# A last stage with shared buffers and turned sums, and an encoder whose first input pieces are split between the first weight pieces

**Profile.** One profiled execution on the slowest core, in us unless ns is written; L12 is line 12 of the kernel. 1 busy time (PEld: TensorE's weight loads), 2 busy tenths in 40 slices (PEclk: granted clock), 3 DMA queues, 4 the chain that ended last, 5 costly groups with the idle time before them and its releaser, 6 DMA issues. The chain is left out here.

```text
span 3219.1 us, 39106 instructions
## 1 busy us (share of the span) xinstructions
PE 3000.2 (93%) x15288; PEld 2465.6 (77%) x15288; DVE 1320.9 (41%) x1857; ACT 1054.7 (33%) x1482; POOL 1019.0 (32%) x480
## 2 busy tenths in 40 slices
PE   7999999998999999999799999699999789998687
PEld 5787788877877788888588888588888667776565
DVE  1104343201111433320255665534334239999732
ACT  2112233212111322221233332323333237776532
POOL 3444444443444444444333333123222140000000
PEclk9999999999999999999899999899999899999788
DMA  4332223433322333333411010214452352225100
GB/s 144 111 102 97 92 92 117 138 138 123 115 100 98 95 98 104 104 118 124 168 42 41 28 42 15 97 57 160 150 206 93 112 206 85 94 100 219 40 1 13
DMA packets 116303, 328.28 MB, mean 102 GB/s; under 512 B 16082, under 2 KB 49874, under 8 KB 104916
## 3 DMA queue, kind: packets, MB, share of 16 engines
q1 hardware_dynamic: 109396, 283.51, 25.5%
q0 software_dynamic: 6784, 43.06, 3.8%
HBM read 260.47 MB, written 66.06 MB: 101 GB/s over the span
## 5 line engine op out<-in xcount | busy, mean ns | idle before, releaser
L229 POOL TENSOR_TENSOR w_lo<-raw,w_hi 128x1024 fp32r<-128x1024 f32 x272 | 658.2, 2420 | 897.0 <-ACT w_hi L197 897.0
L197 ACT ACTIVATE w_hi<-raw 128x1024 fp32r<-128x1024 f32 x272 | 288.5, 1061 | 1152.5 <-PE acc L263 1142.4
L261 PE MATMUL acc<-w_hi,a_hi 128*128 128x512 f32 x1152 | 456.6, 396 | 43.5 <-POOL w_lo L229 33.9
L263 PE MATMUL acc<-w_hi,a_lo 128*128 128x512 f32 x1152 | 450.0, 391 | 0.0
L262 PE MATMUL acc<-w_lo,a_hi 128*128 128x512 f32 x1152 | 449.9, 391 | 0.0
L261 PEld LDWEIGHTS acc<-w_hi,a_hi 128*128 128x128 f32 x1152 | 217.2, 189 | 99.4 <-issue 34.3
L263 PEld LDWEIGHTS acc<-w_hi,a_lo 128*128 128x128 f32 x1152 | 217.0, 188 | 46.3
L262 PEld LDWEIGHTS acc<-w_lo,a_hi 128*128 128x128 f32 x1152 | 217.3, 189 | 43.3
L559 PE MATMUL qk_acc<-s_hi,qk_hi 128*128 128x512 f32 x512 | 205.2, 401 | 23.2 <-POOL s_lo L526 19.7
L261 PE MATMUL acc<-b_hi,w_hi 128*128 128x512 f32 x512 | 203.2, 397 | 1.6 <-DVE hid_i L337 1.6
L261 PE MATMUL acc<-a_hi,w_hi 128*128 128x512 f32 x512 | 200.0, 391 | 3.2 <-POOL w_lo L229 3.2
(11 more groups left out here) (265 smaller groups left out, 6451.1 us busy)
## 6 DMA issues: line engine op xcount, KB each, us to landing
raw<-enc_w SPq DMA_DIRECT2D x272, 512.0 KB, 3.5
s_raw<-s_t SPq DMA_DIRECT2D x32, 1024.0 KB, 7.4
a_t<-a_out SPq DMA_DIRECT2D x64, 512.0 KB, 5.0
a_in_sb<-a_t POOLq DMA_DIRECT2D x32, 1024.0 KB, 5.1
late_w<-piece SPq DMA_DIRECT2D x18, 512.0 KB, 5.4
hid_r<-x_t SPq DMA_DIRECT2D x8, 1024.0 KB, 9.3
s_t<-hid_r SPq DMA_DIRECT2D x32, 256.0 KB, 3.7
s_t<-hid_i SPq DMA_DIRECT2D x32, 256.0 KB, 3.8
```

The costliest lines, as they stand in the source:

```text
L197: act.activation(w_hi[:, u % 2], raw[:, u % 2], ACT.Copy).then_inc(w_hi_done, 1)
L229: pool.tensor_tensor(w_lo[:, u % 2], raw[:, u % 2], w_hi[:, u % 2], ALU.subtract).then_inc(raw_free, 1)
L261: pe.matmul(acc[t][:, :], s_hi, m_hi, start=(k == 0), stop=False)
L263: mm = pe.matmul(acc[t][:, :], s_lo, m_hi, start=False, stop=(k == KT - 1))
```

**Timings so far.**

- median of 3 runs: 3220.27 us (3218.28 to 3220.36)
- the profiled execution: 3220.84 us, span 3219.1 us
- TensorE matmuls busy: 3000.2 us (93%)
- VectorE busy: 1320.9 us (41%)
- ScalarE busy: 1054.7 us (33%)
- GpSimd busy: 1019.0 us (32%)
- mean granted clock of TensorE: 0.967

**Task.**

```python
def enc(W1, b1, g, be, W2, b2):
    h = gelu(_ln(x @ W1.T + b1, g, be))
    return (h @ W2.T + b2).reshape(Bsz, N, D)          # N = 4, D = 512
...
R = einsum('bnd,ned->bne', attn_r, int_Wr) - einsum('bnd,ned->bne', attn_i, int_Wi)
I = einsum('bnd,ned->bne', attn_r, int_Wi) + einsum('bnd,ned->bne', attn_i, int_Wr)
phase = arctan2(Ii * Rj - Ri * Ij, Ri * Rj + Ii * Ij)
f = cos(phase) * strength[..., None]                   # strength: rows gathered from four tables
sup_r = einsum('bijd,bjd->bd', f, R)
sup_i = einsum('bijd,bjd->bd', f, I)
norm = sqrt(sum(sup_r ** 2 + sup_i ** 2, axis=-1) + 1e-08)
mr = sup_r / norm @ meas_Mr.T - sup_i / norm @ meas_Mi.T
mi = sup_r / norm @ meas_Mi.T + sup_i / norm @ meas_Mr.T
z = gelu(_ln(sqrt(mr ** 2 + mi ** 2) @ post_W.T + post_b, post_g, post_be))
h = relu(concatenate([z, r_x], axis=1) @ W_top1 + b_top1)
y = relu(h @ W_top2 + b_top2) @ W_top3
```

**Change tried.** In the encoder, the transfer of the first weight piece is issued first, and the input pieces and the small parameters follow between it and the next ones. ScalarE splits one input piece behind the first weight piece, three before the second and four before the third, and each split waits only for the piece of the buffer that it overwrites.

The values stage and the last stage share three buffers. During the values stage GpSimd gathers the strengths, and in its last tile the first rotation weights are loaded and split and the first two rotation inputs are loaded. In the last stage ScalarE makes the indicator of a zero with `Sign` (VectorE did it with a comparison) and the squared sum with an accumulating `Square` (VectorE reduced it); the halved strengths and the changed diagonal make up for the sign's range. VectorE weights and sums the real and imaginary part with one instruction each. TensorE turns the sums of each tile as they come, between the rotations, and their split halves go to DRAM; they are read back ready for the measurement, whose weights are laid out by column block. The steps of the first half's amplitude stand at set places within the last tile, and the last tile is turned between the first layers of the first half. `meas_w` is stored in another order by the host's layout.

```diff
-    def load_x(sp, half):
-
-        for q in range(4):
+    def load_x(sp, half, qs=range(4)):
+
+        for q in qs:
             sp.dma_start(hid[0][:, q, :], dram["x_t"][half, :, q * 4:(q + 1) * 4, :]).then_inc(x_in[q], 16)
...
-            sp.dma_start(ln_cols[:, :, :, :], dram["ln_cols"]).then_inc(params_in, 16)
-            sp.dma_start(b2_cols[:, :], dram["b2_cols"]).then_inc(params_in, 16)
-            load_x(sp, 0)
...
                             sp.dma_start(raw[:, u % 2], dram["enc_w"][ci, u]).then_inc(raw_full[u % 2], 16)
+                            if u == 0 and kind == TOP:
+                                with sp.If(half < NHALF - 1):
+                                    load_x(sp, 0, (0,))
+                            if u == 1 and kind == TOP:
+                                with sp.If(half < NHALF - 1):
+                                    load_x(sp, 0, (1, 2, 3))
+                                    sp.dma_start(ln_cols[:, :, :, :], dram["ln_cols"]).then_inc(params_in, 16)
+                                    sp.dma_start(b2_cols[:, :], dram["b2_cols"]).then_inc(params_in, 16)
...
-            act.wait_ge(params_in, 32)
+            act.preload_act_table_set("gelu_and_others")
             with act.Fori(0, NHALF) as half:
-                for u in range(XU):
+                def split_x(u):
                     act.wait_ge(x_in[u // 2], half * 16 + 16)
-                    if u == 0:
-
+                    if u < UNITS - 1:
+
+                        act.wait_ge(w_free, half * (CHUNKS * (UNITS - 1)) + (u + 1))
+                    else:
                         act.wait_ge(acc_done, half * (4 * CHUNKS))
                     act.activation(a_hi[:, u * UNIT_K:(u + 1) * UNIT_K, :], x_unit(u), ACT.Copy
                                    ).then_inc(x_hi_done, 1)
+
                 for first, enc, kind, turn_enc in phases:
...
                         for u in range(UNITS):
+                            if kind == TOP and u in (1, 2):
+                                for xu in ((1, 2, 3), (4, 5, 6, 7))[u - 1]:
+                                    split_x(xu)
...
+                                act.wait_ge(w_free, half * (CHUNKS * (UNITS - 1)) + ci * (UNITS - 1) + (UNITS - 1 + max(u - 1, 0)))
                             act.activation(w_hi[:, u % 2], raw[:, u % 2], ACT.Copy).then_inc(w_hi_done, 1)
+                            if kind == TOP and u == 0:
+                                split_x(0)
+                            if kind == TOP and u == 2:
+                                act.wait_ge(params_in, 32)
...
         @block.tensor
         def _(pe):
+            pe.sem_inc(w_free, UNITS - 1)
...
-    v_hi, v_lo = sb("wv_hi", [P, 2, DK, D], F32R), sb("wv_lo", [P, 2, DK, D], F32R)
+    int_w0, a_in_sb = consts["int_w0"], consts["a_in_sb"]
+    strength = consts["strength"]
+    ids = sb("ids_sb", [P, TILES, N], I32)[:, :, :]
+    v_hi, v_lo = int_w0[:, 0], int_w0[:, 1]
     o_hi, o_lo = sb("wo_hi", [P, HEADS, D], F32R), sb("wo_lo", [P, HEADS, D], F32R)
...
-    s_hi, s_lo = sb("s2_hi", [P, 2, DK, N * P], F32R), sb("s2_lo", [P, 2, DK, N * P], F32R)
+    s_hi = a_in_sb.rearrange("p i c r f -> p i (c r) f")
+    s_lo = sb("s2_lo", [P, 2, DK, N * P], F32R)
...
+            def load_next(t):
+
+                sp.wait_ge(s_lo_done[t], TILES)
+                sp.dma_start(s_raw[:, t], dram["int_w"][t]).then_inc(next_w_in[t], 16)
...
+                else:
+                    load_next(0)
+                    load_next(1)
...
+                    if tile == TILES - 1 and j < 2:
+                        act.wait_ge(next_w_in[j], 16)
+                        act.wait_ge(v_done, v_count(tile, GROUPS - 1, j))
+                        act.activation(v_hi[:, j], s_raw[:, j], ACT.Copy).then_inc(next_hi, 1)
...
+            def look_up(t):
+
+                for f in range(N):
+                    pool.indirect_dma_start(
+                        out=strength[:, t, f * N:(f + 1) * N], out_offset=None, in_=dram[f"tbl_{f}"],
+                        in_offset=bass.IndirectOffsetOnAxis(ap=ids[:, t, f:f + 1], axis=0)).then_inc(strength_in, 16)
+
+            def load_next(n):
+
+                pool.dma_start(a_in_sb[:, n].rearrange("p c r f -> p (c r f)"),
+                               dram["a_t"][0, n].rearrange("p c r f -> p (c r f)")).then_inc(next_a_in, 16)
+
             for tile in range(TILES):
                 for g in range(GROUPS):
                     spread(tile, g)
+                if tile == 0:
+                    pool.wait_ge(ids_in, 16)
+                look_up(tile)
+            for half in range(HALVES):
+                pool.wait_ge(a_stored[half], 64)
+            pool.wait_ge(v_done, v_count(TILES - 1, GROUPS - 1, 1))
+            for n in range(2):
+                load_next(n)
+            pool.wait_ge(strength_in, 16 * TILES * N)
+            pool.wait_ge(next_a_in, 32)
...
+                    if tile == TILES - 1 and 0 < j < 3:
+                        dve.wait_ge(next_hi, j)
+                        dve.tensor_tensor(v_lo[:, j - 1], s_raw[:, j - 1], v_hi[:, j - 1].bitcast(F32), ALU.subtract
+                                          ).then_inc(next_lo, 1)
...
-        int_w = [early(f"int_w{n}", [P, 2, 2, DK, D], F32R) for n in range(N)]
-        a_in_sb = early("a_in_sb", [P, BUFS, 2, 2, DK * P], F32R)
+        int_w = [int_w0] + [early(f"int_w{n}", [P, 2, 2, DK, D], F32R) for n in range(1, N)]
         ri_rows = early("ri_rows", [P, 2, 2, N, D])
-        cos, sin, zero, inv, im2, tsum, psum, qsum, term = [early(x, [P, N, H])[:, :, :] for x in (
-            "cos", "sin", "zero", "inv", "im2", "tsum", "psum", "qsum", "term")]
-
-    meas_hi, meas_lo = [sb(f"meas_{x}", [P, 2, DK, D], F32R) for x in ("hi", "lo")]
+        cos, sin, zero, inv, im2, tsum = [early(x, [P, N, H])[:, :, :] for x in (
+            "cos", "sin", "zero", "inv", "im2", "tsum")]
+        pq = early("pq", [P, 2, N, H])
+        psum, qsum, term = pq[:, 0], pq[:, 1], inv
...
+    sup_hi, sup_lo = int_w0[:, 0], int_w0[:, 1]
+    z_hi, z_lo = [a_in_sb[:, i].rearrange("p c r f -> p (c r) f") for i in range(2)]
...
+    AMP_AT = (2, 3, 6, 7)
...
-    def order(unit, begin, cosine, sine, end, beside):
+    def z_col(tile, i, j):
+        return half_s[:, tile, i * N + j:i * N + j + 1]
+
+    def half_sup(part):
+
+        return part[:, :, :, (TPH - 1) * P:TPH * P]
+
+    def order(unit, begin, cosine, turn_sup, sine, end, sums, beside):
 
         for n in range(N):
             unit(0, n)
         for tile in range(TILES):
             for h in range(2):
+                def note(p):
+                    if tile == LAST:
+                        beside(h * 5 + p)
+
                 begin(tile, h)
-                if tile == LAST:
-                    beside(h, 0)
+                note(0)
                 cosine(tile, h)
+                if h == 1 and tile > 0:
+                    turn_sup(tile - 1)
                 if tile < LAST:
                     unit(tile + 1, 2 * h)
+                note(1)
                 sine(tile, h)
                 if tile < LAST:
                     unit(tile + 1, 2 * h + 1)
-                else:
-                    beside(h, 1)
+                note(2)
                 end(tile, h)
+                note(3)
+                sums(tile, h)
+                note(4)
 
     with nc.Block() as block:
 
         @block.sync
...
+            def spill(tile):
+
+                sp.wait_ge(st_lo, 2 * tile + 2)
+                sp.dma_start(dram["sup_t"][tile // TPH, :, :, tile % TPH, :],
+                             turned_sup[:, :, :, :, :].rearrange("p c r k b -> p (c r k) b").bitcast(F32)
+                             ).then_inc(st_stored, 16)
...
+                act.activation(zero, inv, ACT.Sign, bias=neg_above[:, 0:1]).then_inc(zero_done, 1)
...
-                act.activation(im2.rearrange("p n f -> p (n f)"),
-                               sup[:, :, :].rearrange("p r f -> p (r f)"), ACT.Square).then_inc(norm_steps, 1)
+                act.activation(im2.rearrange("p n f -> p (n f)"), sup[:, :, :].rearrange("p r f -> p (r f)"),
+                               ACT.Square, accum_out=norm[:, 0:1]).then_inc(norm_steps, 1)
...
+            def turn_sup(tile):
+                if tile > 0:
+                    act.wait_ge(st_stored, 16 * tile)
+                for r in range(2):
+                    act.wait_ge(st_turned, 2 * tile + r + 1)
+                    act.activation(turned_sup[:, 0, r].rearrange("p k b -> p (k b)"), turn[r][:, :], ACT.Copy
+                                   ).then_inc(st_hi, 1)
+
...
-            def turn_sup(half):
-                pe.wait_ge(sup_in[half], 16 * (TPH - half))
-                if half > 0:
-                    pe.wait_ge(sup_ready, TILES)
-
-                def src(i, t):
-                    rows_ = sup if half > 0 and t == TPH - 1 else sup_row[:, t]
-                    return rows_[:, i // DK, i % DK * P:(i % DK + 1) * P]
-
```

(161 more changed lines are left out.)

254 lines of the change are left out of this document (131 added, 123 removed).

**After the run.** Change in run time: -2.3%.

The kernel takes 3146.8 us after the change (median of four runs, 3145.5 to 3148.9) against 3220.3 before (3218.3 to 3222.8): a ratio of 0.9773 (95% interval 0.976 to 0.9785), 73.6 us less. The profiled execution of after is the slowest of the four, 3148.9 us, with a span of 3147.2.

The account below looks back on a forecast made before the run. The prediction took the matrix engine to bound the encoder and, in the last stage, VectorE to be 98.9% busy and TensorE 96.5%. Encoder 16, next layer 50 and tail 9 sum to 75 us: 3145 us, range 3118 to 3174.

Parts of the forecast that it names:

- The encoder, forecast at 16 us: Encoder: with one input piece ahead, first matmul near 12 us, the gap at the batch's second half near 4; 16 us gained.
- The start of the chain, forecast 23 us sooner: Last stage: with both waits moved into the stage before, the vector chain starts near 2623, 23 us sooner.
- The pace of the steady part: Last stage's tiles: TensorE needs about 46.5 us a tile against 46.9 before, so little more is won.
- The eight transposes of a tile: Last stage: TensorE takes in eight transposes, 1.98 us, beside 192 matmuls of 44.5 us in each tile.
- VectorE's saving of 1.6 us: Last stage: VectorE loses about 1.6 us of work a tile.
- The next layer, forecast 50 us sooner: Layer behind the last stage: its start moves from 3063.3 to near 3013, 50 us sooner.
- the store of the sums: End of the last stage: the 10.2 us that this store holds VectorE goes.
- The block of transposes and splits: Around 2989 to 2997: most of this block goes; the measurement's products run beside the last tile.
- The tail, forecast to lose 9 us: Behind the next layer's start: 24 transposes with their splits leave the tail, some 9 us.
- ScalarE as the pace: Slower case, chance 0.02: ScalarE's added work, 3 us more in each of 16 half tiles, and colliding loads give 3235 us.

**Why the time came out as predicted, and which steps did not.**

**The main cause.** The kernel became 73.6 us faster mostly because the waits at the start and behind the end of the long chain of vector work in the last stage are gone. In the two traces the chain's first step, the squares of the first tile, moves from 2646.6 to 2612.5, and the first matmul of the layer behind the chain (`post` in the code) from 3063.3 to 3003.7. Of the 71.9 us between the spans the encoder has 6.0. Another 11.8 come between its last matmul and the last stage's first: with the first input and weights loaded already, TensorE's idle time there fell from 20.2 to 9.5 us. Then 16.4 come at the start of the chain, 14.2 along it, 11.2 between its last sums and the next layer, and 13.7 between that layer and the measurement's products of the second half, less 1.4 at the end. The 14.2 lie in the last two tiles: the last took 56.0 us and not 68.7, the one before it 47.1 and not 50.4; the other six lost a little. Three runs bear on these shares by time. With the 32 look-ups of the strengths again in the last stage the kernel took 16.5 us more. With the amplitudes of the first half again in blocks, two of them behind the last sums, it took 10.4 us more, but up to 5.8 of these are a wait for GpSimd that this order adds. The encoder's part alone, put into the kernel before, gave 9.4 us (5.5 to 13.2). The other shares, those of the early inputs and of the sums turned tile by tile among them, are read from the traces alone.

**The encoder, forecast at 16 us: half right.** (The forecast's own two terms, from 22.2 to 12 and from 11.7 to 4, add up to 17.9.) The start held: the first matmul was expected near 12 us and came at 11.05. The wait where the second half of the batch begins was expected to fall from 11.7 to 4 us and rose to 13.3. The step that failed took the order of ScalarE's splits, its copies of the high halves, for the only cause. The split of the first weight piece now leads, but that piece was asked for at 789.56, behind the stores of the first half's results, and ScalarE had it at 794.43, 9 us after that half's last matmul (785.45). With the two first pieces asked for ahead of those stores the wait was 5.0 us, near the forecast's 4; the kernel then took 3134.9 us.

**The start of the chain, forecast 23 us sooner: right, and a little small.** The first tile was expected to take 49 us of matmuls (written as 32 x 12, though a tile has 192; the 49 fits 192) and to release the chain at once. It took 48.0 (2564.45 to 2612.46) and did. Without the encoder's 6.0 the start came 28.2 us sooner: the stage's first matmul also came 3.5 us earlier than the 2574 that the estimate began with (2564.45 + 6.0 = 2570.5). That the look-ups had held the chain is shown: put back, they landed at 2619.98, the chain started 62.7 us behind the stage's first matmul, and the kernel took 16.5 us more.

**The pace of the steady part: right that little would be won, wrong in what sets it.** The forecast had TensorE set the tile at 46.5 us against 46.9 before. The tile took 47.1, and TensorE was not what set it. It ran on without a break until about 2790, at 45.3 us a tile, and then had about 1.5 us of idle time in each. Two terms failed. The eight transposes of a tile were priced at 1.98 us, a row from a stretch in which the granted clock was 0.50; at a granted clock of 1.00 they put off the next product by 0.79. And VectorE's saving of 1.6 us was to leave it below TensorE. Its own work did fall, by 1.2 for the comparisons and 1.3 for the norm, less 1.2 for the low halves of the turned sums. But each tile got about 1.05 us of waits for ScalarE's sine terms, which now stand behind the squared sum and the normalising, and the steps that form the sums' first terms take 0.4 more; with that the saving was given back. With the comparisons alone put back on VectorE, the tile took 48.29 us in the traced execution, the slowest of five, and the waits stayed as they were; so there VectorE's own work set the tile. By time that run decides nothing (3151.2 us, 3145.8 to 3156.7). The other terms are counted from the traces and were not put to a run.

**The next layer, forecast 50 us sooner: right in size, in part by luck.** It came 59.6 us sooner, 53.6 without the encoder: 28.2 by the earlier start of the chain (forecast 23), 14.2 along the chain and 11.2 behind it. One term of this step failed: the store of the sums was to give back 10.2 us of VectorE. That is the length of the transfer; VectorE stood still for only 3.36 us of it in the kernel before. The block of transposes and splits within the last tile is gone too, and the last tile is 12.7 us shorter; no run shows what each cause has of these. What the step did not name made up for it, the places of the amplitudes: their steps now stand between those of the last tile, so the layer starts 0.7 us behind the last sums and not 11.8.

**The tail, forecast to lose 9 us with 24 transposes and their splits: too small.** The lead was 59.6 us at the next layer's first matmul and 71.9 at the end, so the tail became 12.3 shorter. The measurement's products of the second half start 13.3 us behind the next layer and not 27.0, and 1.4 us are given back after that.

So 3145 us was near the 3146.8 measured partly because the misses cancel: the encoder gave some 7 to 10 us less than forecast, the next layer and the tail some 3 each more, and within the next layer the unnamed 11.2 us of the amplitudes stand against the store's 3.4 in place of 10.2. ScalarE as the pace, the way in which the change might have made the kernel slower, did not come: its busy time rose from 74.9 to 79.6 in 100 us, and its lateness costs about a microsecond a tile.

**What to carry to other kernels.**

Before a reordered split or copy is credited with a wait, follow the wait back to the transfer behind it and to what stands ahead of that transfer in its queue: here the request behind a store kept a wait of 13.3 us, and asking sooner cut it to 5.0. When the long chain of a stage is bound by one engine, look first at what delays its start and at what lies between its end and the next consumer, since these gave 39 us here, and the last tile another 12.7, while the pace of the tiles before it did not improve. The length of a transfer is not the wait for it: the store of 10.24 us held VectorE for 3.36. A price taken from a row holds for the clock of that row, so read the granted clock of the stretch with it.

**What was not expected of the hardware.**

Eight transposes of 128x128 in the middle of the products were about twice as fast as eight near the end of the kernel before. The timeline of TensorE in after, at a granted clock of 1.00, then that of before and the stretch with its granted clock (the third column from the end):

```profile
2723.38 1.03 PE L1552 MATMUL f_turn<-ident,sup 128*128 128x128 f32 x8
2724.17 0.48 PE L1518 MATMUL f_acc_a<-int_w,a_in_sb_shared 128*128 128x512 f32 x1
```

```profile
2995.02 1.97 PE L1422 MATMUL f_turn<-ident,sup_row 128*128 128x128 f32 x8 [0.56 <-DVE sup_lo L1725]
```

```profile
2995.00:2997.00 2.00, 1.97 (x8) 1.43 (x8) 0.89 (x2) 0.69 (x2) 0.00 (x0) 0.50 0.00 0
```

From the start of the first to the end of the last (the profile models these ends) they took 1.03 us in the one and 1.97 in the other, a factor of 1.9, for which the clock is enough. The next product started 0.79 us behind the first transpose, as it overlaps the last ones; this is what the transposes cost in the row of products.

The granted clock in the encoder differs between kernels whose code is the same there. The stretch from 640 to 660 us in after, and in the run with the look-ups put back:

```profile
640.00:660.00 20.00, 16.55 (x66) 13.19 (x66) 2.79 (x4) 3.17 (x3) 7.07 (x3) 0.91 0.31 111
```

```profile
640.00:660.00 20.00, 17.57 (x78) 14.23 (x77) 2.79 (x4) 4.24 (x4) 7.86 (x4) 1.00 0.37 135
```

The last matmul of the encoder's first half started at 785.45 in the one and at 782.79 in the other. So a difference of 2 or 3 us in the encoder need not come from an edit, and this is why, of the 11.9 us by which the kernel with its weight pieces asked for early was faster, only the 8.3 of the wait are credited to that. What sets these stretches of lower clock is open.
